# Scan block and top-2 mixture of experts: stage 1 in chunks of 512 tokens, and fp16 halves made from gathered rows

## The chip, the cores and the metric

The kernel runs on one core of a Trainium2 chip. The metric is the device time of one execution in microseconds (us).

## The reference, cut to what matters

```python
x                                            # (8, 512, 256) fp32, 4096 tokens
ah = tanh(a)
y[t] = ah * y[t-1] + b * x[t]                # along the 512 positions, per channel
x = layernorm(x + y @ w_out.T + b_out)
logits = x @ router_w.T                      # 8 experts
top_w, top_i = top_k(softmax(logits), 2);  top_w /= sum(top_w)
h = gelu(einsum('nc,ech->enh', x, w1))       # w1: (8, 256, 1024)
y = einsum('enh,ehc->enc', h, w2)            # w2: (8, 1024, 256)
x = layernorm(x + einsum('ne,enc->nc', comb, y))
```

`comb` holds the two weights of a token at its two experts and 0 elsewhere. The kernel computes only the two chosen experts of each token.

## The kernel before, in words

Every engine has a program of its own and they meet at semaphores. Where a piece of work is pipelined, `skewed` (L28) writes out for one engine a loop over steps: in step s a stage with lag l works on item s - l, and the order of the list is the order on the engine. A stage with lag None runs in the first steps only and gets the step's number. On DVE `link` makes each small operation wait for the one before.

**Stage 1** takes 16 chunks of 256 tokens, two for each of the 8 sequences. SP loads a chunk in a ring of four. PE transposes it (`transpose_x`, L520), ACT multiplies by b (`scale_b`, L644), DVE runs the recurrence (`scan`, L766), PE multiplies by w_out (`project`, L530), POOL adds x and b_out ahead (`residual`, L442), DVE adds that (`add`, L779) and takes the statistics (L786, L793). ACT takes the square root (`deviation`, L654), DVE inverts and normalises (`normalise`, L805). The normalised rows, scaled by 2048, are stored as fp32 in xs_rows. ACT makes their fp16 high half (`high_part`, L662), POOL the low half (`low_part`, L448), and both go to xh_rows. PE transposes the normalised rows again (L541), ACT copies them, PE makes the logits (L551). All the while SP loads the weights, 1 MB a matrix, and ACT squares them (`square`, L632) for a common scale of each of w1 and w2.

**Routing** is mostly DVE: softmax and the two best experts for all 4096 tokens at once (L848 to L869), ranks by two PE matmuls and a scan (L872), the slot of each choice in a list sorted by expert and padded to tiles of 256 (L876 to L900). The one-hot tables (L908 to L911, two halves) and 64 PE matmuls (L584) turn the slots into three index lists: gather row, weight row, scatter row (L948 to L960). Between, `sqm` and a POOL reduction give the weight scales (L461, L919 to L928). The route weights go out to w_rows.

**Expert stage.** Each tile of 256 slots belongs to one expert, and every fp32 product is made of three fp16 matmuls. For a tile POOL issues two gathers of fp16 rows (L472), two gathers of weights (L483) and, three steps later, two scatters that add into xs_rows (L493). SP transposes the gathered rows by DMA (L383). PE does `up` (48 matmuls, L603 to L605) and, a step later, `down` (48 matmuls, L621 to L623). ACT does `gelu` (L724) and `copy_y` (L732), DVE splits the gelu into two fp16 halves (`split`, L975: L981 and L983 four times). In the first steps ACT also makes the high half of an expert's two weight matrices (`split_high`, L719, 2 x 128x2048) and DVE the low half (`split_low`, L942). ACT starts with experts 0 and 1 ahead of the loop.

**End.** SP loads the summed rows back, eight times 512 KB, two in flight at a time (L387 to L393). DVE takes statistics, ACT and POOL apply them, SP stores, two in flight and behind the last load (L395 to L401).

## Time and profile before

| | |
|---|---|
| median of 3 runs | 582.56 us (581.01 to 583.95) |
| the profiled execution: its time, its span | 581.6 us, 579.9 us |
| busy: PE, DVE, POOL, ACT | 464.1, 338.4, 340.9, 247.8 us |
| chain that ended last: PE, DVE, DMA, POOL, issue | 59%, 18%, 6%, 5%, 5% |
| mean granted PE clock of the execution | 0.905 |
| read from HBM, written | 35.17 MB, 22.32 MB |

The span is the time from the first to the last recorded instruction of this one execution; its own device time is 1.7 us longer. The chain is followed back from the last instruction through whatever released each step. Busy shares are averages over three stages of different kinds.

### The profile page before, as it was taken

What the parts mean: (1) busy time and instruction counts of PE and PEld (TensorE: products, weight loads), DVE (VectorE), ACT (ScalarE), POOL (GpSimd) and SP (SyncE); (2) the same over time, 40 slices, a digit from 0 to 9 for tenths busy, and PEclk for the clock granted to TensorE, in tenths of its full rate; (3) what the DMA queues carried; (4) which work ended last, traced back from release to release, by engine and by line L of the source; (5) the groups of instructions that cost most, each with busy time, mean ns of one, the idle gap of its engine ahead of it and who ended that gap; (6) DMA issues with size and microseconds to landing.
All of it is one profiled execution on the core that took longest, in us unless ns stands there. A gap on an engine that the chain in (4) does not pass through costs nothing.

```text
span 579.9 us, 12792 instructions
## 1 busy us (share of the span) xinstructions
PE 464.1 (80%) x3913; PEld 407.7 (70%) x3914; DVE 338.4 (58%) x617; ACT 247.8 (43%) x387; POOL 340.9 (59%) x279
## 2 busy tenths in 40 slices
PE   3878877051399989999999999999999999999100
PEld 2666657041288878888888888888888888888100
DVE  1899996898199975535436345354453543633082
ACT  2365466945086753333233243332432323323154
POOL 6244545115718888767766767677676676755233
PEclk9998897555599999999999999999999999999655
DMA  4877959900422453534545445454463444642578
GB/s 132 303 224 217 295 192 372 351 1 2 91 55 39 63 84 71 93 68 74 75 72 81 72 75 80 72 79 66 72 89 66 76 77 72 84 64 22 100 214 305
DMA packets 88794, 67.28 MB, mean 116 GB/s; under 512 B 45688, under 2 KB 84416, under 8 KB 88768
## 3 DMA queue, kind: packets, MB, share of 16 engines
q1 hardware_dynamic: 62544, 38.84, 24.5%
q0 software_dynamic: 16128, 18.93, 21.8%
q10 hardware_dynamic: 10096, 9.19, 4.7%
q8 instruction: 14, 0.23, 0.2%
q14 instruction: 12, 0.10, 0.1%
HBM read 35.17 MB, written 22.32 MB: 99 GB/s over the span
## 4 chain that ended last, share of the span: by engine, by line
PE 59%; DVE 18%; DMA 6%; POOL 5%; issue 5%; ACT 2%; ACTq 1%; SPq 1%; DVEq 0%; POOLq 0%
PE bank L603 10%; PE bank L604 10%; PE bank L605 10%; PE bank L623 9%; PE bank L622 9%; PE bank L621 9%; DVE wbuf L813 5%; DVE arena L774 3%; POOL arena L472 3%; DVE stats L790 2%; POOL xs_rows L493 2%; DMA arena<-arena 2%; DVE fstats L994 2%; DMA xs_rows<-arena,idx 1%; DMA arena<-xh_rows,idx 1%
## 5 line engine op out<-in xcount | busy, mean ns | idle before, releaser
L603 PE MATMUL bank<-arena,wbuf 128*128 128x256 f16 x576 | 158.0, 274 | 24.1 <-DMA arena<-arena 23.2
L981 DVE TENSOR_SCALAR arena<-arena,hs 128x512 f16<-128x512 f32 x144 | 71.0, 493 | 172.1 <-ACT arena L729 169.1
L493 POOL DMA_INDIRECT xs_rows<-arena,idx x72 | 120.5, 1674 | 80.1 <-ACT arena L738 61.7
L604 PE MATMUL bank<-arena,wbuf 128*128 128x256 f16 x576 | 158.0, 274 | 0.0
L605 PE MATMUL bank<-arena,wbuf 128*128 128x256 f16 x576 | 157.9, 274 | 0.0
L621 PE MATMUL bank<-wbuf,arena 128*128 x576 | 157.0, 273 | 1.0 <-ACT arena L738 1.0
L622 PE MATMUL bank<-wbuf,arena 128*128 x576 | 157.0, 273 | 0.0
L623 PE MATMUL bank<-wbuf,arena 128*128 x576 | 157.0, 273 | 0.0
L729 ACT ACTIVATE arena<-bank,unz 128x512 f32<-128x512 f32 x144 | 98.8, 688 | 94.1 <-PE bank L605 93.4
L983 DVE SCALAR_TENSOR_TENSOR arena<-arena,hs 128x512 f16<-128x512 f32 x144 | 108.3, 752 | 5.1
L472 POOL DMA_INDIRECT arena<-xh_rows,idx x72 | 80.3, 1116 | 35.1 <-issue 33.6
L483 POOL DMA_INDIRECT wsl<-w_rows,idx x72 | 81.2, 1128 | 21.9 <-issue 21.6
L738 ACT ACTIVATE arena<-bank,wsl 128x256 f32<-128x256 f32 x72 | 30.2, 470 | 149.5 <-PE bank L623 149.5
L603 PEld LDWEIGHTS bank<-arena,wbuf 128*128 x576 | 56.7, 98 | 32.5 <-issue 25.6
L621 PEld LDWEIGHTS bank<-wbuf,arena 128*128 128x128 f16 x576 | 56.4, 98 | 7.8 <-issue 1.3
L605 PEld LDWEIGHTS bank<-arena,wbuf 128*128 x576 | 56.7, 98 | 6.9
L604 PEld LDWEIGHTS bank<-arena,wbuf 128*128 x576 | 56.7, 98 | 6.8
L622 PEld LDWEIGHTS bank<-wbuf,arena 128*128 128x128 f16 x576 | 56.4, 98 | 6.6
L623 PEld LDWEIGHTS bank<-wbuf,arena 128*128 128x128 f16 x576 | 56.4, 98 | 6.5
L450 POOL TENSOR_TENSOR wbuf<-wbuf 128x512 f16<-128x512 f32 x16 | 18.9, 1178 | 45.0 <-ACT wbuf L666 45.0
L537 PE MATMUL bank<-wbuf,arena 128*128 128x256 f32 x128 | 36.5, 435 | 7.7 <-DVE arena L774 7.7
L942 DVE SCALAR_TENSOR_TENSOR wbuf<-wbuf,ws 128x2048 f16<-128x2048 f32 x16 | 36.8, 2342 | 1.4 <-ACT wbuf L719 1.4
(144 smaller groups left out, 424.3 us busy)
## 6 DMA issues: line engine op xcount, KB each, us to landing
wbuf<-L_ffn_w SPq DMA_DIRECT2D x16, 1024.0 KB, 6.6
xs_rows<-wbuf ACTq DMA_DIRECT2D x17, 256.0 KB, 5.8
wbuf<-L_attn_x SPq DMA_DIRECT2D x16, 256.0 KB, 3.8
xh_rows<-wbuf ACTq DMA_DIRECT2D x16, 256.0 KB, 6.5
wbuf<-xs_rows SPq DMA_DIRECT2D x8, 512.0 KB, 4.7
out<-wbuf SPq DMA_DIRECT2D x8, 512.0 KB, 3.2
arena<-xh_rows,idx POOLq DMA_INDIRECT x72, 2.8
arena<-arena SPq DMA_TRANSPOSE x72
```

The lines of the kernel that those rows point to most:

```text
L472: nc.gpsimd.indirect_dma_start(out=xg[u][:, q, :], out_offset=None, in_=xh_rows, in_offset=column(0, j, q)).then_inc(xg_loaded[u], 16)
L483: nc.gpsimd.indirect_dma_start(out=wsl[u][:, q:q + 1], out_offset=None, in_=w_rows, in_offset=column(1, j, q)).then_inc(wsl_loaded[u], 16)
L493: nc.gpsimd.indirect_dma_start(out=xs_rows, out_offset=column(2, j, q), in_=ys[u][:, q, :], in_offset=None, compute_op=ALU.add).then_inc(y ...
L603: pe.matmul(o, w_hi, x_hi, start=(dc == 0), stop=False)
L604: pe.matmul(o, w_hi, x_lo, start=False, stop=False)
L605: last = pe.matmul(o, w_lo, x_hi, start=False, stop=(dc == DC - 1))
L621: pe.matmul(o, hh[u][:, hc, c], w_hi, start=(hc == 0), stop=False)
L622: pe.matmul(o, hh[u][:, hc, c], w_lo, start=False, stop=False)
L623: last = pe.matmul(o, hl[u][:, hc, c], w_hi, start=False, stop=(hc == HC - 1))
L729: act.activation(g[:, q, :], bank[q][:, :], ACT.Gelu, scale=unz[:, 0:1]).then_inc(gelu_done, 1)
L981: dve.tensor_scalar(hi, g[:, q, :], hs[:, 0:1], None, ALU.mult).then_inc(hh_done, 1)
L983: dve.scalar_tensor_tensor(out=lo, in0=g[:, q, :], scalar=hs[:, 0:1], in1=hi, op0=ALU.mult, op1=ALU.subtract).then_inc(h_ready, 1)
```

## The change

**Stage 1** takes 8 chunks of 512 tokens, a sequence each. A partition now holds four neighbouring tokens. b is folded into w_out (`w_aug`), which also gets the router's 8 columns behind it: router_w with its mean taken off, times w_out. PE transposes x, ACT copies it with b_out added (`copy_xT`), and PE adds x itself and its logits to the projection, as fp32 matmuls with an identity and the router's rows (`r_aug`). DVE scans straight from PSUM with the decay broadcast. ACT normalises, with a shift and a scale; DVE scales the 8 logits. Nothing is stored in fp16, and POOL has no work in the chunks.

PE and the orders of ACT and DVE in stage 1:

```diff
+            def project(c):
+                u = c % 2
+                for i in range(FT):
+                    o = quad[:, i, 0:DE]
+                    if c >= 1:
+                        pe.wait_ge(norm_done, FT * (c - 1) + i + 1)
+                    if i == 0:
+                        pe.wait_ge(scan_done, 2 * c + 1)
+                        pe.wait_ge(xT_copied, 2 * c + 2)
+                    pe.matmul(o, y[u][:, 0, i::FT], w_aug[:, 0, :], start=True, stop=False)
+                    pe.matmul(o[:, 0:P + E], xT[u][:, 0, i, :], r_aug[:, 0, :], start=False, stop=False)
+                    pe.matmul(o[:, P:DE], xT[u][:, 1, i, :], r_aug[:, 1, :], start=False, stop=False)
+                    if i == 0:
+                        pe.wait_ge(scan_done, 2 * c + 2)
+                    pe.matmul(o, y[u][:, 1, i::FT], w_aug[:, 1, :], start=False, stop=True).then_inc(res_done, 1)
...
-            skewed(pe, NCH, [(0, transpose_x), (2, project), (4, transpose_xs), (5, logits)], unroll=RING)
...
+            for c in range(B):
+                project(c)
+                if c + 2 < B:
+                    transpose_x(c + 2)
```

```diff
+            def copy_xT(c):
+                u = c % 2
+                if c >= 2:
+                    act.wait_ge(res_done, FT * (c - 1))
...
+                    act.wait_ge(xT_done, 2 * c + dc + 1)
+                    act.activation(xT[u][:, dc, :, :], bank[2 * u + dc].rearrange("p (q i) -> p i q", i=FT),
+                                   ACT.Identity, bias=ab[:, 2, dc:dc + 1]).then_inc(xT_copied, 1)
...
+            def normalise(c, h):
+                u = c % 2
...
+                act.wait_ge(scaled, 2 * c + h + 1)
+                for i in (2 * h, 2 * h + 1):
+                    act.activation(xs[c % SR][:, i, :].rearrange("p (c q) -> p c q", c=DC), res_of(i), ACT.Identity,
+                                   bias=shift[u][:, i:i + 1], scale=rstd[u][:, i:i + 1]).then_inc(norm_done, 1)
...
-            skewed(act, NCH, [(3, deviation), (0, scale_b), (4, high_part), (4, copy_xsT), (5, store_x),
-                              (5, square_w1)], unroll=RING)
...
+            for c in range(B):
+                deviation(c, 0)
+                normalise(c, 0)
+                if c < B - 1:
+                    square(0, c, w1_loaded)
+                deviation(c, 1)
+                normalise(c, 1)
+                if c + 2 < B:
+                    copy_xT(c + 2)
+                store_xs(c)
```

```diff
-            skewed(dve, NCH, [(1, scan), (3, invert), (2, add), (3, normalise), (2, statistics), (2, aggregate)],
-                   unroll=RING)
...
+            def scan(c, dc):
+                u = c % 2
+                dve.wait_ge(xT_copied, 2 * c + dc + 1)
+                if c >= 2:
+                    dve.wait_ge(res_done, FT * (c - 1))
+                dve.tensor_tensor_scan(out=y[u][:, dc, :], data0=th[:, dc:dc + 1].to_broadcast([P, S]),
+                                       data1=bank[2 * u + dc][:, :], initial=0.0, op0=ALU.mult, op1=ALU.add
+                                       ).then_inc(scan_done, 1)
...
+            for c in range(B):
+                if c + 1 < B:
+                    scan(c + 1, 0)
+                statistics(c, 0)
+                if c + 1 < B:
+                    scan(c + 1, 1)
+                scales(c, 0)
+                statistics(c, 1)
+                scales(c, 1)
+                if c % 2 == 1:
+                    choose((c - 1) * FT)
```

On ACT, stage 1 before, one step of the loop (its stages belong to different chunks):

```order
L659 ACTIVATE std<-mv,eps 128x2
L650 ACTIVATE arena<-bank,ab 128x256 x2
L666 ACTIVATE wbuf<-wbuf 128x2x256
L682 ACTIVATE arena<-bank 128x512
L670 DMA xs_rows<-wbuf 128x2x256
L674 DMA xh_rows<-wbuf 128x2x512
L636 ACTIVATE wbuf,sq<-wbuf 128x2048
```

and after, one chunk:

```order
L598 ACTIVATE std<-mv,eps 128x2
L606 ACTIVATE arena<-quad,shift,rstd 128x256 x2
L583 ACTIVATE wbuf,sq<-wbuf 128x2048
L598 ACTIVATE std<-mv,eps 128x2
L606 ACTIVATE arena<-quad,shift,rstd 128x256 x2
L592 ACTIVATE arena<-bank,ab 128x512 x2
L611 DMA xs_rows<-arena 128x1024
```

L598 is the square root, L606 the normalisation, L583 the square of an expert's weights, L592 the copy of x^T. The normalisation moved here from DVE, and the square stands between the halves of a chunk.

**Routing.** The choice of experts is made on 1024 tokens at a time inside stage 1 (`choose`, after chunks 1, 3, 5 and 7) from the logits themselves, with DVE's maximum of eight. Softmax is replaced by the difference of the two best logits. The scan over tiles comes ahead of the rank matmuls. One signed number a slot comes out of one PSUM bank instead of two numbers out of two. The weight scale comes from a sum of squares by PE, and w1's scale and the expert table are made between the two halves of the one-hot tables.

```diff
             dve.wait_ge(rank_done, 1)
-            link(dve.tensor_tensor_scan(out=incl[:, :, :].rearrange("p e t -> p (e t)"),
-                                        data0=keep[:, :, :].rearrange("p e t -> p (e t)"),
-                                        data1=bank[4][:, 0:E * NT],
-                                        initial=0.0, op0=ALU.mult, op1=ALU.add))
-            link(dve.tensor_copy(cnt[:, :], incl[:, :, NT - 1]))
-
...
+            cnt = bank[3][:, E * NT:E * NT + E]
+            ranks = bank[3][:, 0:E * NT].rearrange("p (e t) -> p e t", e=E)
+            link(dve.tensor_tensor(few, tile_k[:, :, :], cnt.unsqueeze(2).to_broadcast([P, E, NT // 2]), ALU.is_lt))
...
+            link(dve.scalar_tensor_tensor(out=slot, in0=base[:, :].unsqueeze(2).to_broadcast([P, E, NT]),
+                                          scalar=float(SL), in1=ranks, op0=ALU.mult, op1=ALU.add))
+            for k in range(K):
+                last = dve.tensor_tensor(prod[:, k], oh12[:, k], slot.rearrange("p e t -> p t e"), ALU.mult)
+            link(last)
+            with nc.allow_low_precision(reason="one whole number below 2 ** 14 and zeros"):
+                link(dve.tensor_reduce(sli[:, :, :], prod, AX.X, ALU.add))
...
+            dve.wait_ge(consts_made, 2)
+            for r in range(SR):
+                dve.wait_ge(xs_stored[r], 16 * (B // SR))
```

**Expert stage.** The rows are gathered as fp32 from xs_rows, ACT makes their fp16 high half (`xhi`) and DVE the low half (`xlo`), two new stages of each tile. The scatters add into a copy of xs_rows, acc_rows, which SP makes by one DMA of 4 MB.

```diff
             def gather(j, u, half):
                 if j >= 2:
-                    pool.wait_ge(xgT_ready[u], 32 * half)
+                    pool.wait_ge(xg_ready, j - 1)
                 for q in range(SUB):
                     nc.gpsimd.indirect_dma_start(
-                        out=xg[u][:, q, :], out_offset=None, in_=xh_rows, in_offset=column(0, j, q)
-                        ).then_inc(xg_loaded[u], 16)
-
+                        out=xgf[u][:, q, :], out_offset=None, in_=xs_rows, in_offset=column(0, j, q)
+                        ).then_inc(xgf_loaded[u], 16)
...
             def scatter(j, u, half):
+                if j == 0:
+                    pool.wait_ge(acc_copied, 16)
+                    pool.wait_ge(dump_ready, 16)
...
-                        out=xs_rows, out_offset=column(2, j, q),
+                        out=acc_rows, out_offset=column(2, j, q),
```

```diff
+            def xhi(j, u, half):
+                act.wait_ge(xgf_loaded[u], 32 * (half + 1))
+                if later(j):
+                    apart(act, xgT_ready[u], 32 * half)
+                act.activation(xg[u][:, :, 0:D], xgf[u], ACT.Copy, scale=XS).then_inc(xhi_done, 1)
...
-            split_high(1)
+            def split_highs(s):
+                if s:
+                    for m in range(2):
+                        split_high(m, s)
...
-            skewed(act, NJ, [(0, gelu), (None, lambda s: split_high(s + 2)), (1, copy_y)], first=E - 2,
+            skewed(act, NJ, [(0, xhi), (1, gelu), (None, split_highs), (2, copy_y)], first=E,
                    last=LAST, there=tiles_used(act))
```

```diff
+                    weight_scale(0)
+                    dve.tensor_scalar(unz[:, :], pow2[:, 0:1], 1.0 / (S_TOP * XS), None, ALU.mult)
+                    dve.tensor_scalar(hs[:, :], ipow2[:, 0:1], S_TOP / 16, None, ALU.mult)
+                    link(dve.tensor_tensor(endt[:, :], base[:, :], nt[:, :], ALU.add))
+                    dve.tensor_scalar(used[:, :], endt[0:1, E - 1:E], float(NJ - LAST), None, ALU.max)
+                    link(dve.tensor_tensor(past[:, :, :], iota_j[0:1, :, :],
+                                           endt[0:1, :].unsqueeze(1).to_broadcast([1, NJ, E]), ALU.is_ge))
+                    link(dve.tensor_reduce(expf[:, :], past[:, :, :], AX.X, ALU.add))
+                    dve.tensor_scalar(expert[:, 0:NJ], expf[:, :], float(E - 1), None, ALU.min
+                                      ).then_inc(tables_ready, 1)
+
...
+            def xlo(j, u, half):
+                dve.wait_ge(xhi_done, j + 1)
+                dve.scalar_tensor_tensor(out=xg[u][:, :, D:2 * D], in0=xgf[u], scalar=XS, in1=xg[u][:, :, 0:D],
+                                         op0=ALU.mult, op1=ALU.subtract).then_inc(xg_ready, 1)
...
-            skewed(dve, NJ, [(1, split), (None, lambda s: split_low(s + 1))], first=E - 1,
-                   last=LAST, there=tiles_used(dve))
...
+            def split_lows(s):
+                if s == 0:
+                    split_low(1, 0)
+                else:
+                    for m in range(2):
+                        split_low(m, s)
+
+            skewed(dve, NJ, [(0, xlo), (None, split_lows), (1, split)], first=E, last=LAST, there=tiles_used(dve))
```

On DVE, the first steps of the expert stage before, from the low weight parts ahead of the loop:

```order
L942 SCALAR_TENSOR_TENSOR wbuf<-wbuf,ws 128x2048 x2
L322 TENSOR_LOAD used
L322 ISA x2
L942 SCALAR_TENSOR_TENSOR wbuf<-wbuf,ws 128x2048 x2
L981 TENSOR_SCALAR arena<-arena,hs 128x512
L983 SCALAR_TENSOR_TENSOR arena<-arena,hs 128x512
...
L942 SCALAR_TENSOR_TENSOR wbuf<-wbuf,ws 128x2048 x2
```

and after:

```order
L308 TENSOR_LOAD used
L308 ISA x2
L911 SCALAR_TENSOR_TENSOR arena<-desk,arena 128x2x256
L878 SCALAR_TENSOR_TENSOR wbuf<-wbuf,ws 128x2048
L911 SCALAR_TENSOR_TENSOR arena<-desk,arena 128x2x256
L878 SCALAR_TENSOR_TENSOR wbuf<-wbuf,ws 128x2048 x2
L921 TENSOR_SCALAR arena<-arena,hs 128x512
L923 SCALAR_TENSOR_TENSOR arena<-arena,hs 128x512
...
L911 SCALAR_TENSOR_TENSOR arena<-desk,arena 128x2x256
```

L911 is `xlo`, L942 and L878 a low weight part, L981 with L983 and L921 with L923 a quarter of the split of gelu. Before, the low parts of experts 0 and 1 stand ahead of the split of tile 0, and those of expert 2 behind it. After, `xlo` of tiles 0 and 1 has come in, those of expert 1 stand directly ahead of the split of tile 0, and so on for each step to expert 7.

**End.** ACT issues the eight loads at once, SP only stores, and neither waits for the transfer two before it.

```diff
-            def load_f(c, u, half):
-                if later(c):
...
-                             of[:, bass.ds(c * FT, FT), :]).then_inc(f_stored[u], 16)
-
-            sp.wait_ge(all_added, 1)
-            skewed(sp, NF, [(0, load_f)], first=NF)
-            skewed(sp, NF, [(0, store_f)], first=NF)
-            for u in range(2):
...
+            act.wait_ge(all_added, 1)
+            for c in range(B):
+                act.dma_start(rf[:, c * FT:(c + 1) * FT, :], acc_c[c]).then_inc(f_loaded[c], 16)
```

## Rows read from the trace of the kernel before

**Rows 1.** Table by stages (us): each engine's busy time, granted PE clock, DMA share, GB/s
```profile
15.30:97.00 81.70, 64.03 (x352) 52.24 (x352) 75.53 (x158) 44.73 (x89) 32.93 (x27) 0.94 0.80 260
...
207.00:538.70 331.70, 330.34 (x3022) 295.12 (x3019) 158.23 (x250) 115.09 (x188) 230.91 (x187) 1.00 0.46 73
```

**Rows 2.** Groups by line and form: count | busy us, mean ns | idle before, releaser
```profile
L603 PE MATMUL bank<-arena,wbuf 128*128 128x256 f16 x576 | 158.0, 274 | 24.1 <-DMA arena<-arena 23.2 <-issue 0.9
...
L983 DVE SCALAR_TENSOR_TENSOR arena<-arena,hs 128x512 f16<-128x512 f32 x144 | 108.3, 752 | 5.1
L729 ACT ACTIVATE arena<-bank,unz 128x512 f32<-128x512 f32 x144 | 98.8, 688 | 94.1 <-PE bank L605 93.4 <-DVE arena L983 0.6
...
L636 ACT ACTIVATE wbuf<-wbuf 128x2048 bf16<-128x2048 f32 x12 | 22.9, 1908 | 1.3 <-POOL wbuf L450 0.6
...
L650 ACT ACTIVATE arena<-bank,ab 128x256 f32<-128x256 f32 x32 | 13.1, 462 | 2.2 <-PE bank L526 1.3 <-DVE arena L774 0.9
```

**Rows 3.** Timeline of stage 1's beginning, all engines: start us, us, engine, line
```profile
9.46 1.28 ACT L695 ACT_TABLE_LOAD   x1 [9.46 <-DMA wbuf<-L_attn_b_out]
...
22.75 0.72 DVE L813 TENSOR_SCALAR wbuf<-arena,mv,rstd 128x256 f32<-128x256 f32 x2
...
26.39 2.36 DVE L813 TENSOR_SCALAR wbuf<-arena,mv,rstd 128x256 f32<-128x256 f32 x2
```

**Rows 4.** Timeline of DVE in the routing
```profile
111.54 0.69 DVE L872 TENSOR_TENSOR_SCAN incl<-keep,bank 128x256 f32<-128x256 f32 x1 [0.70 <-PE bank L578]
...
113.32 0.17 DVE L883 TENSOR_TENSOR_SCAN endt<-one_e,nt 128x8 f32<-128x8 f32 x1
...
117.74 1.46 DVE L908 TENSOR_TENSOR arena<-arena,slj 128x2496 f16<-128x2496 f16 x1
...
122.89 1.45 DVE L908 TENSOR_TENSOR arena<-arena,slj 128x2496 f16<-128x2496 f16 x1
...
133.00 0.24 DVE L948 COPY v<-bank 128x78 f32<-128x78 f32 x1 [2.73 <-PE bank L584]
```

**Rows 5.** Timelines around the first gather, and of a later gather: POOL, DVE, SP
```profile
137.16 9.59 POOL L472 DMA_INDIRECT arena<-xh_rows,idx  x1 [12.58 <-issue]
...
136.45 9.12 DVE L942 SCALAR_TENSOR_TENSOR wbuf<-wbuf,ws 128x2048 f16<-128x2048 f32 x4
...
149.88 5.58 SPq L383 DMA_TRANSPOSE arena<-arena  x4
...
183.85 2.55 POOL L472 DMA_INDIRECT arena<-xh_rows,idx  x1 [0.30 <-issue]
```

**Rows 6.** Timeline of ACT and DVE in the first expert steps
```profile
162.35 3.88 ACT L719 ACTIVATE wbuf<-wbuf,ws 128x2048 f16<-128x2048 f32 x2
...
164.37 4.62 DVE L942 SCALAR_TENSOR_TENSOR wbuf<-wbuf,ws 128x2048 f16<-128x2048 f32 x2 [0.61 <-ACT wbuf L719]
...
173.64 4.61 DVE L942 SCALAR_TENSOR_TENSOR wbuf<-wbuf,ws 128x2048 f16<-128x2048 f32 x2
```

**Rows 7.** Timeline of one later tile: PE's weight loads, POOL, SP
```profile
353.87 0.10 PEld L603 LDWEIGHTS bank<-arena,wbuf 128*128 x1
...
355.99 1.62 POOL L493 DMA_INDIRECT xs_rows<-arena,idx  x1 [1.60 <-ACT arena L738]
...
356.44 23.52 SPq L383 DMA_TRANSPOSE arena<-arena  x6
...
364.35 0.10 PEld L603 LDWEIGHTS bank<-arena,wbuf 128*128 x1
```

**Rows 8.** Chain of waits, 195 to 230 us: the transposes of one tile
```profile
201.27 1.21 SPq L383
202.52 3.91 DMA arena<-arena
```

**Rows 9.** Timeline of the end: ACT's last outputs, SP's last store
```profile
569.95 3.06 ACT L756 ACTIVATE wbuf<-wbuf,fshift,frstd 128x256 f32<-128x256 f32 x6
...
576.46 0.37 SPq L400 DMA_DIRECT2D out<-wbuf  x1
```

More of the change, by code:

```diff
@@ new lines, in split_high @@
+            def split_high(m, e):
+                if e:
+                    act.wait_ge(w_ready, 2 * (e - 1) + m + 1)
+                act.activation(w16(m, e, 0, WE), wbuf[m][:, e + 1, :], ACT.Copy, scale=ws[:, m:m + 1]
+                               ).then_inc(whi_done, 1)
+            square(0, E - 1, w1_loaded)
+            square(1, 0, w2_loaded)
+            act.wait_ge(gap_done, 1)
+            act.activation(gap[:, :], gap[:, :], ACT.Exp).then_inc(exp_done, 1)
+            for e in range(1, E):
+                square(1, e, w2_loaded)
```

895 lines of the change are left out of this document (400 added, 495 removed).

## The prediction

> **What bounds the kernel now.** I read the time by stages first, since the busy shares of the whole span mix three kinds of work. The table of windows [rows 1] cuts the span at the first projection (15.3), the last normalisation of stage 1 (97.0), the finished indices (135.2), the first expert matmul (154.2) and the last one (538.7). From 207 on PE is busy 330.3 of 331.7 us at the full clock: no other engine matters there. 36 tiles ran (576 matmuls a line at 16 a tile [rows 2]). A tile begins with up's weight load at 353.87 and the next at 364.35 [rows 7], 10.48 us. 36 of them are 377.3, the stage took 384.5. So what can be won is in the 154.2 us ahead of it, the few us of its start-up, and the 41.2 behind it.
>
> Stage 1 runs on DVE: 75.5 busy of 81.7 us [rows 1], 5.1 us for each of 16 chunks of 256 tokens. Two normalisations on DVE take 0.72 us together when POOL is idle and 2.36 beside a POOL addition [rows 3]. Then DVE works alone through the routing.
>
> **Stage 1: its last normalisation at 97.0 moves to 88.5.** The small loads land at 9.46 [rows 3]. Behind them stand on ACT a table load (1.28 [rows 3]), tanh, two copies of x^T (0.6 each, somewhat under L729's 0.69 for as large a tile out of PSUM [rows 2]) and nine small copies, with PE between them: I count 5 us to the parameters at 14.5, 3 to the first residual tiles, and 7.2 for chunk 0's statistics, scan, scales, square and normalisations: 24.7.
>
> A chunk is now 512 tokens, and its halves pass between DVE and ACT in a fixed order (the order rows of ACT). From one chunk's last normalisation: copy of x^T 0.6; scan 1.22 (8 columns take 0.17 and 256 take 0.69 [rows 4], 2.06 ns a column); statistics of half 0, 1.1; second scan 1.22, which hides the square root; scales 0.5; two normalisations on ACT 0.9 (0.46 each, as L650 [rows 2]), beside which DVE has the statistics of half 1. Then ACT squares an expert's weights, 1.91 [rows 2] and 0.19 to read the sum. Only behind that come the square root of half 1, 0.3, scales 0.5 and normalisations 0.9: **9.35 us**. Every second chunk DVE also chooses experts: 8 maxima at 0.1 and 10 operations of 64 elements, which I estimate at 0.23 (8 elements take 0.17 [rows 4]) each, 3.2 us, of which 1.4 reach the next scan. So 24.7 + 6 x 9.35 + 3 x 1.4 = 85.0, and 3.5 for the last chunk, which has no scan, copy or square in it. **-8.5 us.** The residual and the logits folded into PE I cost at nothing: 24 fp32 matmuls a chunk at the 0.18 us that one takes now (64.0 us for 352 [rows 1]) are 4.4, under 9.35 at either clock level. If PE needed more, each us above would cost 7. Loads: 260 GB/s carried more bytes in this stage [rows 1]; nothing. Bounds of the term: the scan at 0.96 (half its slope) or 1.38 (twice its 256 columns), -4 to +2.5, and 2 either way for the start.
>
> **Routing: 38.2 becomes 27.7.** From the last scales, 0.9 ahead of the last normalisation: choosing 3.2; scan and ranks 1.7; the slot chain 4.0, by the same operations less the copy, two additions and casts that go. So one-hots start 8.9 behind the last scales; now they start 20.7 behind the last normalisation (117.74 [rows 4]). DVE now also awaits the stores of xs, issued 7 us earlier: hidden. One half's one-hots take 5.15 (117.74 to 122.89). Between the halves now stand the weight scale and the expert table, 15 small operations, 3.0 us, which lay behind them in PE's shadow. Then 5.15 again, the last matmuls 4.95 (to 133.00 [rows 4]) and the first indices 1.45. 8.9 + 5.15 + 3.0 + 5.15 + 4.95 + 1.45 = 28.6 from the scales, 27.7 from the last normalisation. **-10.5.** ACT's squares of w2 end some 22 us behind it, hidden. The copy of 4 MB from xs_rows to acc_rows stands ahead of the route weights and the transposes in SP's queue; it is hidden unless it takes over 25 us.
>
> **Indices to first expert matmul: 19.0 becomes 19.1.** The first gather took 9.59 us [rows 5]; the others take about 0.95. Four weight splits on DVE ran beside it (136.45 to 145.57). A later gather beside two of them took 2.55 and ended at 186.40, 0.9 behind the boundary between the two. The first one let three boundaries pass, so something of its own held it till past 143.3, over 6.1 us. Bounds: 0.95 and 9.59. I take 8.4, nearer to the row of the same instruction, since one split stands beside it now, not four. With 1.9 to start, the second gather issued at 10.6 and 2.7 to land it is 13.3; new are the fp16 half on ACT (0.6) and the rest on DVE (0.75, as L983 [rows 2]); transposes 4.3 (149.88 to the first matmul at 154.2 [rows 5]): 19.1.
> The Trainium skill (GPSIMD Engine Reference, Instruction dispatch) says that the first call of a freshly loaded kernel also pays about 6 us for loading its code; by that page's figure, as an estimate, the sum would be 1.4 us less.
>
> **Expert stage: +12.9.** Here the change costs. Before, DVE split tile s-1 and then the low parts of expert s+1, whose high parts were long there. Now the order rows of DVE show the low parts of expert s ahead of the split of tile s-1, and ACT makes the high parts of expert s only behind the gelu of tile s-1. A loop closes: gelu to first high part 2.02 (162.35 to 164.37); two low parts 4.6; the split of a tile 4.7 (169.0 to 173.64 [rows 6]); last gelu 0.69 [rows 2]: **12.05 us** a step, against 10.48. It is paid for experts 1 to 7. With PE's order: gelu of tile 0 ends 8.25 behind the first matmul; six steps later, at 80.6, the split of tile 6 needs 11.3 more; rows of tile 8, 0.75, and transposes 5.1 (1.21 and 3.91 [rows 8]) let tile 8 start at 97.7. 57 half tiles of 5.24 and 1.0 us of wait in the drain give 397.4, for 384.5. Bounds: 0, if PE is never late, and +20, if it also meets its lower clock level in the gaps.
> Behind expert 7 nothing of this is left. The steps on gathered rows stay in each tile, yet beside work: rows land at 356.4 and the tile is due at 364.35 [rows 7], and transposes take 5.1: 0.6 + 0.75 leaves 1.4 of 2.8 us. ACT's gelu waits 1.5 us behind it and catches up in the tile.
>
> **End: -3.3.** Loads and stores went two at a time and all stores stood on SP behind the loads; the last was issued at 576.46, though ACT finished at 573.01 [rows 9]. Now loads are on ACT's queue, stores on SP's, without that wait: 573.0 and 3.5 to land. Bounds 0 and -5, as both directions then share the DMA engines.
>
> **Sum.** -8.5 - 10.5 + 0.1 + 12.9 - 3.3 = -9.3: a span of 570.6 for 579.9. The profiled execution took 581.6, 1.7 more than its span and 1.0 under the median of 582.56. Predicted: **572.3 us**; my case's own range is 562 to 580.
>
> **The rivals.** *The weight splits don't bind*: for it, the stage lost only 7 us to all causes before; against it, the order rows. It takes off the 12.9: 559.4. *Stage 1 gains nothing*, because ACT and DVE wait for one another more than I count or loads are late: for it, the DMA share there was 0.80 [rows 1]; against it, DVE is rid of 1.6 us of slowed normalisation in each 256 tokens. 572.3 + 8.5 = 580.8. *POOL becomes the bound of the expert stage, slower than before*: POOL idles 1.60 us a tile [rows 7]. A gather beside splits took 1.6 us more [rows 5]. If the new DVE operation, which reads two SBUF tensors, holds POOL's six DMA instructions up like this, it decides from 1.6 us a tile on: one of six delayed costs nothing, two so delayed 1.6 in each of 28 tiles without weight work, 45 us: 617; the end changes sign against before at 0.4 us a tile. Against it: DVE did four such operations a tile already.
> The Trainium skill (SBUF — State Buffer, Who interferes with whom) has such a DVE instruction block a GpSimd one that reads SBUF; the slowed normalisations agree that the two engines hold each other up.
>
> **How the numbers follow.** Forecast 0.62, splits don't bind 0.13, stage 1 gains nothing 0.14, POOL bound 0.11. 554 to 583 takes in the first two and most of the third, with the bounds on their far side. A measurement tells about 0.5% (2.9 us) from no change. Faster by more: 0.60 + 0.13 + 0.05 = 0.78; within it 0.11; slower 0.11.
>
> **What would show it.** Last normalisation near 88.5 and 9.35 to 10.8 us between chunks; one-hots starting 8 to 10 us behind the last scales; first expert matmul at 135; seven steps of 12 us with PE waiting for DVE's split or the transposes, then no PE gap; the last store issued within 0.5 us of the last output. A first matmul after 145, or PE gaps in later tiles, would make the prediction wrong.

## The result and the profile after

The changed kernel takes 573.87 us (median of 4 runs, 572.17 to 574.74), the one before 582.88 beside it: a ratio of 0.9859, 95% interval 0.9833 to 0.9884. Predicted: 572.3 us, range 554 to 583. The profiled execution has a span of 570.2 us; 570.6 was the sum of the prediction.

The stages as in [rows 1], cut at the first projection, last normalisation, finished indices, first expert matmul, start of tile 8 and end of the last expert matmul; columns as there:

```profile
18.30:93.80 75.50, 61.85 (x304) 56.02 (x304) 46.26 (x190) 42.93 (x78) 4.19 (x1) 0.95 0.69 245
93.80:120.80 27.00, 11.09 (x71) 10.21 (x71) 20.33 (x51) 21.38 (x22) 0.00 (x0) 0.50 0.60 214
...
133.40:232.20 98.80, 84.22 (x720) 71.08 (x720) 74.73 (x86) 58.71 (x69) 64.97 (x44) 0.96 0.34 59
232.20:532.70 300.50, 299.29 (x2736) 267.14 (x2736) 151.53 (x251) 109.69 (x195) 209.36 (x166) 1.00 0.44 72
```

DVE had 75.5 busy us of 81.7 in stage 1 [rows 1], now 46.3 of 75.5: no engine is full there any more; the busiest is PE with 61.9. From tile 8 on PE is again busy nearly all the time.

The beginning of stage 1 (timeline: start us, us, engine, line), which answers to [rows 3], with the first of the last two parts of the parameters (L635):

```profile
13.07 0.20 ACT L620 ACTIVATE th<-ab 128x2 f32<-128x2 f32 x1 [8.36 <-DMA wbuf<-L_attn_w_out]
...
17.96 0.27 ACT L635 ACTIVATE wbuf<-quad,ab 128x8 f32<-128x8 f32 x1 [2.30 <-PE quad L507]
```

ACT in one chunk, from its first square root to the next chunk's, and ahead of it the first square root of the chunk before:

```profile
62.14 0.30 ACT L598 ACTIVATE std<-mv,eps 128x2 f32<-128x2 f32 x1 [2.95 <-DVE mv L753]
...
71.06 0.30 ACT L598 ACTIVATE std<-mv,eps 128x2 f32<-128x2 f32 x1 [1.65 <-DVE mv L753]
72.56 1.02 ACT L606 ACTIVATE arena<-quad,shift,rstd 128x256 f32<-128x256 f32 x2 [1.20 <-DVE desk L762]
73.47 1.91 ACT L583 ACTIVATE wbuf<-wbuf 128x2048 bf16<-128x2048 f32 x1
...
75.37 0.29 ACT L598 ACTIVATE std<-mv,eps 128x2 f32<-128x2 f32 x1
76.17 1.02 ACT L606 ACTIVATE arena<-quad,shift,rstd 128x256 f32<-128x256 f32 x2 [0.51 <-DVE desk L762]
...
81.28 0.30 ACT L598 ACTIVATE std<-mv,eps 128x2 f32<-128x2 f32 x1 [2.94 <-DVE mv L753]
```

L598 is the square root, L606 two normalisations, L583 the square of a weight matrix. The cycle is 10.2 us here, a chunk with `choose`; 8.9 without (62.14 to 71.06). In the last chunk DVE's statistics wait for PE, whose tiles follow one another there without a gap (L484 is the first matmul of a tile). The last two rows are windows with columns as in [rows 1], the first of them PE's first tile:

```profile
88.23 0.43 DVE L750 BATCH_NORM_STATS2 stats<-quad 128x6 f32<-128x256 f32 x1 [1.24 <-PE quad L489]
...
91.23 0.43 DVE L750 BATCH_NORM_STATS2 stats<-quad 128x6 f32<-128x256 f32 x1 [1.00 <-PE quad L489]
...
83.39 1.27 PE L484 MATMUL quad<-wbuf,arena 128*128 128x264 f32 x2 [3.23 <-ACT wbuf L606]
...
86.24 0.91 PE L484 MATMUL quad<-wbuf,arena 128*128 128x264 f32 x2
...
90.46 0.73 PE L489 MATMUL quad<-wbuf,arena 128*128 128x264 f32 x2
...
83.39:86.24 2.85, 2.85 (x8) 2.45 (x9) 0.55 (x5) 2.48 (x4) 0.00 (x0) 0.51 0.01 3
86.24:91.20 4.96, 4.95 (x25) 4.43 (x23) 2.06 (x10) 2.34 (x5) 0.00 (x0) 0.94 0.26 106
```

DVE in the routing, answering to [rows 4]: the two halves' one-hots, then the first operation on the found slots.

```profile
101.52 1.46 DVE L859 TENSOR_TENSOR arena<-arena,slj 128x2496 f16<-128x2496 f16 x1
...
109.28 1.44 DVE L859 TENSOR_TENSOR arena<-arena,slj 128x2496 f16<-128x2496 f16 x1
...
119.35 0.24 DVE L884 TENSOR_SCALAR va<-bank 128x78 int32<-128x78 int32 x1 [4.94 <-PE bank L533]
```

Indices to the first matmul, answering to [rows 5]: POOL's first gather, DVE's low part beside it, SP's first transposes, PE's first weight load.

```profile
122.53 2.16 POOL L421 DMA_INDIRECT desk<-xs_rows,idx  x1 [46.15 <-issue]
...
121.27 2.35 DVE L878 SCALAR_TENSOR_TENSOR wbuf<-wbuf,ws 128x2048 f16<-128x2048 f32 x1
...
129.32 6.14 SPq L357 DMA_TRANSPOSE arena<-arena  x3
...
133.40 0.11 PEld L550 LDWEIGHTS bank<-arena,wbuf 128*128 x1 [13.87 <-issue]
```

The first gather takes 2.16 us, not 9.59. The first expert steps, answering to [rows 6]: ACT's high parts of experts 1 and 2, DVE's low parts, and POOL from the scatter of a later step on.

```profile
141.69 3.88 ACT L655 ACTIVATE wbuf<-wbuf,ws 128x2048 f16<-128x2048 f32 x2
...
153.75 3.88 ACT L655 ACTIVATE wbuf<-wbuf,ws 128x2048 f16<-128x2048 f32 x2
...
143.72 4.62 DVE L878 SCALAR_TENSOR_TENSOR wbuf<-wbuf,ws 128x2048 f16<-128x2048 f32 x2 [9.54 <-ACT wbuf L655]
...
155.77 4.61 DVE L878 SCALAR_TENSOR_TENSOR wbuf<-wbuf,ws 128x2048 f16<-128x2048 f32 x2 [2.10 <-ACT wbuf L655]
...
184.22 2.80 POOL L443 DMA_INDIRECT acc_rows<-arena,idx  x1 [0.30 <-issue]
...
193.35 2.75 POOL L421 DMA_INDIRECT desk<-xs_rows,idx  x1 [0.30 <-issue]
196.40 2.80 POOL L443 DMA_INDIRECT acc_rows<-arena,idx  x1 [0.30 <-issue]
```

High and low parts come 12.05 us apart here; the next distance is 12.8 us, and all later ones are 12.2. But from 173 to 231 us POOL isn't idle either, apart from 0.3 us between two DMAs: one scatter takes 2.80 and a gather 2.75 beside the low parts, and its round is 12.18 us (184.22 to 196.40). A later tile, answering to [rows 7]:

```profile
358.17 0.10 PEld L550 LDWEIGHTS bank<-arena,wbuf 128*128 x1
...
360.18 1.63 POOL L443 DMA_INDIRECT acc_rows<-arena,idx  x1 [1.82 <-ACT arena L691]
...
360.26 0.63 ACT L675 ACTIVATE arena<-desk 128x512 f16<-128x512 f32 x1 [0.86 <-DMA desk<-xs_rows,idx]
...
368.65 0.10 PEld L550 LDWEIGHTS bank<-arena,wbuf 128*128 x1
```

10.48 us from tile to tile; POOL is idle 1.82 of them (1.60 [rows 7]). The end, answering to [rows 9]: ACT's last outputs, SP's last store, how long the eight stores take to land, and the instruction that closes POOL's program (a view by source line: count, ns, start):

```profile
561.28 3.04 ACT L716 ACTIVATE wbuf<-wbuf,shift,rstd 128x256 f32<-128x256 f32 x6
...
564.35 0.33 SPq L366 DMA_DIRECT2D out<-wbuf  x1
...
DMA to landing us min/median/max: 2.6/2.9/6.0
...
L104 POOLq DRAIN  x1: 8156/8156/8156, 561.8 to 561.8; - x1
```

The last store is issued 0.03 us behind the last output (564.32) and lands 2.6 us later. The span ends 3.2 us behind that, with POOL's closing instruction, which runs from 561.8 to 570.0.

### The profile page after: what moved, and what is told of

Its sections match the earlier page's. It is cut to its first block, busy times and chain, and to the rows that moved or that the text cites. A ratio compares the mean times of both kernels' runs of the same rounds, so it can differ in the third digit from the quotient of the medians.

```text
span 570.2 us, 12481 instructions
## 1 busy us (share of the span) xinstructions
PE 463.2 (81%) x3861; PEld 410.4 (72%) x3862; DVE 320.1 (56%) x680; ACT 256.4 (45%) x412; POOL 302.6 (53%) x250
## 4 chain that ended last, share of the span: by engine, by line
PE 59%; DVE 13%; ACT 8%; DMA 7%; POOL 6%; issue 5%; SPq 1%; ACTq 1%; POOLq 0%; DVEq 0%
PE bank L550 10%; PE bank L551 9%; PE bank L552 9%; PE quad L569 9%; PE quad L570 9%; PE quad L571 9%; POOL acc_rows L443 3%; ACT wbuf L583 2%; DMA acc_rows<-arena,idx 2%; DVE arena L740 2%; POOL desk L421 2%; ACT wbuf L716 2%; DMA wbuf<-L_attn_w_out 2%; DMA arena<-arena 2%; DVE wbuf L878 2%
## 5 line engine op out<-in xcount | busy, mean ns | idle before, releaser
L443 POOL DMA_INDIRECT acc_rows<-arena,idx x72 | 127.3, 1768 | 84.7 <-ACT arena L691 66.6
L569 PE MATMUL quad<-wbuf,arena 128*128 x576 | 157.1, 273 | 3.4 <-DVE arena L923 2.4
L570 PE MATMUL quad<-wbuf,arena 128*128 x576 | 157.1, 273 | 0.0
L571 PE MATMUL quad<-wbuf,arena 128*128 x576 | 157.0, 273 | 0.0
L421 POOL DMA_INDIRECT desk<-xs_rows,idx x72 | 76.8, 1066 | 67.8 <-issue 67.8
L682 ACT ACTIVATE arena<-bank,unz 128x512 f32<-128x512 f32 x144 | 93.4, 682 | 42.0 <-PE bank L552 28.6
L923 DVE SCALAR_TENSOR_TENSOR arena<-arena,hs 128x512 f16<-128x512 f32 x144 | 108.6, 754 | 5.1
L911 DVE SCALAR_TENSOR_TENSOR arena<-desk,arena 128x512 f16<-128x512 f32 x36 | 24.8, 689 | 135.8 <-ACT arena L675 135.8
L431 POOL DMA_INDIRECT wsl<-w_rows,idx x72 | 79.1, 1098 | 25.9 <-issue 21.6
L691 ACT ACTIVATE arena<-quad,wsl 128x256 f32<-128x256 f32 x72 | 30.1, 469 | 136.8 <-PE quad L571 136.8
L921 DVE TENSOR_SCALAR arena<-arena,hs 128x512 f16<-128x512 f32 x144 | 72.6, 504 | 3.9 <-ACT arena L682 3.6
L569 PEld LDWEIGHTS quad<-wbuf,arena 128*128 128x128 f16 x576 | 56.3, 98 | 11.7 <-issue 4.8
L570 PEld LDWEIGHTS quad<-wbuf,arena 128*128 128x128 f16 x576 | 56.3, 98 | 6.8
L571 PEld LDWEIGHTS quad<-wbuf,arena 128*128 128x128 f16 x576 | 56.4, 98 | 6.4
L878 DVE SCALAR_TENSOR_TENSOR wbuf<-wbuf,ws 128x2048 f16<-128x2048 f32 x16 | 37.0, 2348 | 22.8 <-ACT wbuf L655 22.8
L675 ACT ACTIVATE arena<-desk 128x512 f16<-128x512 f32 x36 | 22.7, 629 | 57.5 <-DMA desk<-xs_rows,idx 57.5
## 6 DMA issues: line engine op xcount, KB each, us to landing
wbuf<-L_ffn_w SPq DMA_DIRECT2D x16, 1024.0 KB, 10.4
```

The lines of the kernel that those rows point to most:

```text
L421: nc.gpsimd.indirect_dma_start(out=xgf[u][:, q, :], out_offset=None, in_=xs_rows, in_offset=column(0, j, q)).then_inc(xgf_loaded[u], 16)
L431: nc.gpsimd.indirect_dma_start(out=wsl[u][:, q:q + 1], out_offset=None, in_=w_rows, in_offset=column(1, j, q)).then_inc(wsl_loaded[u], 16)
L443: nc.gpsimd.indirect_dma_start(out=acc_rows, out_offset=column(2, j, q), in_=ys[u][:, q, :], in_offset=None, compute_op=ALU.add).then_inc( ...
L569: pe.matmul(o, hh[u][:, hc, c], w_hi, start=(hc == 0), stop=False)
L570: pe.matmul(o, hh[u][:, hc, c], w_lo, start=False, stop=False)
L571: last = pe.matmul(o, hl[u][:, hc, c], w_hi, start=False, stop=(hc == HC - 1))
```

## The experiments

All but three start from the changed kernel and edit one thing: the last two put the parts together, and one leaves the route weights out on top of the first edit. A run whose result is given as a span was executed once; the others five or six times. Ratios are to the kernel before, run beside each; the changed kernel's is 0.9859, so 0.0017 is 1 us. "Tile 8" is the start of its first weight load, counted from the first expert matmul, read from the timelines of weight loads (98.8 in the changed kernel: 232.24 less 133.40; 84.4 before).

### The old order of the weight parts

```diff
-            skewed(dve, NJ, [(0, xlo), (None, split_lows), (1, split)], first=E, last=LAST, there=tiles_used(dve))
+            skewed(dve, NJ, [(0, xlo), (None, split_lows), (1, split), (None, next_lows)], first=E, last=LAST,
+                   there=tiles_used(dve))
```

`split_lows` keeps experts 0 and 1, `next_lows` makes expert s+1, and ACT's `split_highs` too.

> The changed kernel with the old order in the expert stage: the weight parts of expert s+1 are made one step ahead of their tile and behind the split of tile s-1 (only those of expert 1 stay ahead of the split of tile 0). My theory, that the loop gelu, high parts, low parts, split, gelu sets the step: the first split starts some 4 us earlier and steps of tiles 2 to 8 take 10.5 us instead of 12.2, so tile 8 starts 84 to 88 us behind the first expert matmul instead of 98.8, and the time is 560 to 563 us (573.9 less 11 to 14). Rival, that POOL sets the step: it has no idle time from 184.2 to 232 in the changed kernel, since its scatters and one gather stretch beside the low weight parts; these parts stay in each step, so the steps stay near 12.2 us, and only the first split's 4 us are won: 568 to 571 us.

Measured: 563.48 us, ratio 0.970 (0.9684 to 0.9716), 9.2 us less, 2 short of the forecast's lower end; tile 8 at 87.5, 11.3 earlier. 1.3 of the rest was lost ahead of the first matmul (134.66). From tile 2 to 3 it is 10.4 us, but the next steps are 11.7, 11.5, 11.2, 13.0 and 10.6, 11.6 on average. POOL in one of them:

```profile
179.26 2.64 POOL L443 DMA_INDIRECT acc_rows<-arena,idx  x1 [0.30 <-issue]
...
190.81 2.64 POOL L443 DMA_INDIRECT acc_rows<-arena,idx  x1 [0.30 <-issue]
```

A round of 11.55 us without a gap. Both are right in part: the order costs 11.3 us up to tile 8, at the lower end of the forecast, and behind it POOL looks like a second bound, 1.1 us above PE's 10.48. The next two runs test that.

### The gathers of route weights left out

```diff
-            skewed(pool, NJ, [(0, gather), (3, scatter), (1, gather_w)], first=NJ - LAST, last=LAST, there=tiles)
+            skewed(pool, NJ, [(0, gather), (3, scatter)], first=NJ - LAST, last=LAST, there=tiles)
...
-                act.wait_ge(wsl_loaded[u], 32 * (half + 1))
```

Once in the changed kernel, once with the old order of the weight parts. These kernels leave out the product with the route weights, so their output isn't the reference's.

> The changed kernel without the gathers of route weights (POOL has four indirect DMAs a tile instead of six, and copy_y multiplies by 1.0: the route weights are left out). Theory, that DVE's order sets the steps of tiles 2 to 8: they stay at 12.0 to 12.1 us (12.18 in the changed kernel), tile 8 starts 98 behind the first matmul. Rival, that POOL sets them: they fall towards 10.5 to 11 us.

> The same omission (no gathers of route weights) in the kernel with the old order of the weight parts, whose steps from tile 4 to 7 took 11.5 us with POOL never idle. Theory, that POOL sets those steps: they fall to 10.5 us, tile 8 starts at 84 behind the first matmul instead of 87.5. Rival, that they are long for another reason (DVE, or the transposes): they stay at 11.5.

Measured: spans 568.4 and 550.9 us; tile 8 at 98.7 and at 83.7. POOL in a step of the first:

```profile
185.20 2.92 POOL L443 DMA_INDIRECT acc_rows<-arena,idx  x1 [4.50 <-ACT arena L690]
...
197.60 2.68 POOL L443 DMA_INDIRECT acc_rows<-arena,idx  x1 [4.72 <-ACT arena L690]
```

In the changed kernel POOL now idles 4.5 to 4.7 us a step (in the brackets), and the steps are no shorter: 12.4 us on average from tile 2 to 8, single ones between 10.7 and 13.7, against 12.2. DVE's order sets them without POOL's help. With the old order the omission brings 3.8 us up to tile 8 and steps of 10.5 to 10.6 us from tile 3 on: there POOL was the bound. (The span falls by 9.4 us; the rest lies ahead of the first matmul and behind the last one.) By these rows the two bounds, 12.05 and 11.55 us, lie 0.5 us apart, and taking away one shows the other.

### The start-up: loads behind the parameters

```diff
-            for c in range(XR):
+            load_x(0)
+            sp.wait_ge(small_loaded, 16 * 5)
+            for c in range(1, XR):
                 load_x(c)
```

> The changed kernel, but SP issues the loads of chunks 1 and 2 and of the first weights only when the small parameter loads have landed. Theory, that these loads crowd the small ones out (landed at 13.07 us, 9.46 in the kernel before) and everything in stage 1 hangs on them: the small loads land at 9.5 or before, the first normalisation ends at 26 to 27 instead of 30.1, all later times move by the same 3 to 4 us: 570 to 571 us. Rival, that stage 1 is bound by its loads (DMA share over 0.9 to 68 us): later loads are late instead, the last normalisation stays at 93 to 94, and the time stays 573.5 to 574.5 us.

Measured: 568.53 us, ratio 0.9787 (0.9766 to 0.9808), 4.2 us less. ACT's tanh, the first instruction that needs the small loads, and the last parameters:

```profile
5.85 0.20 ACT L622 ACTIVATE th<-ab 128x2 f32<-128x2 f32 x1 [1.15 <-DMA wbuf<-L_attn_w_out]
...
12.72 0.27 ACT L637 ACTIVATE wbuf<-quad,ab 128x8 f32<-128x8 f32 x1 [4.04 <-PE quad L509]
```

The small loads land at 5.85 instead of 13.07. Chunk 0's last normalisation ends at 24.8 (30.15 before this edit), the last one of the stage at 88.35, both 5.4 us earlier. So stage 1 isn't bound by its later loads. Of the 5.4 us, 4.9 are left at the first matmul and 3.8 at tile 8. That 24.8 is also the 24.7 of my forecast is chance: the loads land 3.6 us ahead of the 9.46 that it assumed, and the work behind them takes 3.7 us more than it allowed, in part because PE waits 1.6 us for chunk 1's rows ahead of the parameters.

### The square of the weights behind the chunk

```diff
                 normalise(c, 0)
-                if c < B - 1:
-                    square(0, c, w1_loaded)
                 deviation(c, 1)
...
                 store_xs(c)
+                if c < B - 1:
+                    square(0, c, w1_loaded)
```

> The changed kernel with ACT's square of a weight matrix moved from between the two halves of a chunk to behind the copy of x^T and the store. Theory, that the order of ACT sets the chunk's cycle of 8.9 and 10.15 us: DVE no longer waits 2.3 us for the second square root; a cycle falls by 1 to 2 us until PE (7.5 to 8.5 busy us a chunk) is the bound, the last normalisation comes 6 to 10 us earlier than 93.8: 564 to 568 us. Rival, that PE, or its wait for the PSUM tile that the normalisation frees, already sets the cycle: less than 2 us, 572 to 574 us.

Measured: 565.34 us, ratio 0.9722 (0.9704 to 0.9739), 8.0 us less. The last normalisation ends at 84.4, 9.4 earlier; a cycle is 7.0 us, or 8.3 with `choose`, for the same PE work. So ACT's order was the bound of a chunk, and the folded residual and logits cost nothing at 8.9. At 7.0 they no longer come free: PE is busy for the whole of such a cycle, so it is the next bound.

```profile
58.80:65.84 7.04, 7.04 (x41) 6.80 (x42) 4.86 (x16) 5.45 (x11) 0.01 (x1) 1.00 1.06 383
```

Some of it is lost later: from the first gather to the first expert matmul (125.97) 12.8 us pass, not 10.9. The transposes of tile 0 run beside the store of route weights, issued just ahead of them, whose second part takes 7.4 us to land here (5.8 in the changed kernel; the last row below is that of the store, L349). That it slows the transposes is argued, not tested alone:

```profile
116.83 1.01 SPq L349 DMA_DIRECT2D w_rows<-wab  x2
120.03 9.05 SPq L357 DMA_TRANSPOSE arena<-arena  x4
...
DMA to landing us min/median/max: 3.8/5.6/7.4
```

### The scale of w1 and the expert table behind the one-hots

```diff
-                if h == 0:
+                if h == 1:
                     weight_scale(0)
...
             last.then_inc(place_done, 1)
+            pe.wait_ge(ws_ready, 1)
             sum_squares(1)
```

> The changed kernel with the 15 small DVE operations (scale of w1, expert table) moved from between the two one-hot halves to behind the second, in the shadow of PE's last 32 placing matmuls. Theory, that all of DVE's work ahead of the second half counts in full: 2.7 us from 106.59 to 109.28 go, indices at 118.1 instead of 120.8, 571.0 to 571.5 us. Rival: the scale of w1 now comes at about 114.5, so the first weight's high part on ACT and its low part on DVE come later, and the first gather waits for the end of that low part or PE for the first weights: 0 to 1 us won, 573 to 574 us.

Measured: 570.82 us, ratio 0.9817 (0.9802 to 0.9831), 2.4 us less. The second half begins at 107.07 instead of 109.28, the first gather at 120.34 instead of 122.53: 2.2 of the 2.7 us. The gain in time, 2.4 us, is little more than the uncertainty of the two ratios (1.5 and 0.9 us).

### What held the first gather

Three more low parts beside it:

```diff
+            for spot in (hh[0], hh[1], hl[0]):
+                dve.scalar_tensor_tensor(out=flat(spot), in0=wbuf[0][:, 1, :], scalar=ws[:, 0:1],
+                                         in1=w16(0, 0, 0, WE), op0=ALU.mult, op1=ALU.subtract)
             split_low(0, 0)
```

> The changed kernel with three more DVE operations of the low part's form and size (2.35 us each) directly ahead of the first low part, written to places that are free then, so that four stand beside the first gather as in the kernel before. Question: what made the first gather take 9.59 us there and 2.16 here. Theory, that POOL is held up as long as DVE's run of such operations lasts: the gather again ends about 1.1 us behind the last of the four and takes 8.5 to 9.5 us. Rival, that the cost belonged to the gather itself (its first use) and is gone here for another reason: it takes 2 to 3.5 us, ending at a boundary between two of them. The whole span grows by about 7 us either way, since DVE's work is on the path (577 to 579).

```profile
123.72 2.16 POOL L421 DMA_INDIRECT desk<-xs_rows,idx  x1 [45.47 <-issue]
126.19 1.74 POOL L421 DMA_INDIRECT desk<-xs_rows,idx  x1 [0.30 <-issue]
128.23 1.94 POOL L421 DMA_INDIRECT desk<-xs_rows,idx  x1 [0.30 <-issue]
130.47 1.95 POOL L421 DMA_INDIRECT desk<-xs_rows,idx  x1 [0.30 <-issue]
```

2.16 us again (the span is 576.6): each gather ends about 1 us behind a boundary between two of DVE's operations, and the second to fourth, 0.95 to 0.98 us in the changed kernel, now take 1.7 to 2.0. The first theory is wrong. The reduction put back, early and late:

```diff
+            pool.wait_ge(both_ready, B // 2 + 1)
+            nc.gpsimd.partition_all_reduce(par[1][:, :], par[0][:, :], P, bass.bass_isa.ReduceOp.max
+                                           ).then_inc(par_done, 1)
```

(late: it waits for `onehot_ready`, 2).

> The changed kernel with the POOL reduction over partitions put back (on a scrap tile, when the ranks are known, its result unused). Theory of the rival cause, that after this reduction the first indirect DMA costs POOL several us again: the first gather takes 6 to 9 us with one low part beside it, and the first expert matmul comes 5 to 7 us later (575 to 577 us span). Theory, that only DVE's low parts hold it up: 2.2 us as in the changed kernel, span 570 to 571.

> As the run with the POOL reduction put back, but later: it starts when the second half's one-hots are ready (about 114.5), 8 us ahead of the first gather, where the kernel before had 14 us between them and the earlier run 25. Theory, that POOL needs some 22 us after such a reduction before it can issue an indirect DMA (in the kernel before the reduction ended at 124.57 and the first gather at 146.75): the first gather now ends at about 137, so takes 13 to 15 us, and the span is 582 to 585. Rival, that the 9.59 us had another cause: 2.2 us again, span 570 to 575.

```profile
114.66 0.38 POOL L419 PARTITION_ALL_REDUCE par<-par  x1 [38.06 <-DVE arena L870]
122.57 2.23 POOL L429 DMA_INDIRECT desk<-xs_rows,idx  x1 [7.52 <-issue]
```

2.23 us both times. (The spans, 574.5 and 573.2, are 4.3 and 3.0 us longer in other places.) Neither the low parts alone nor the reduction alone gives the 9.59 us. Both together, or a first gather of fp16 rows, wasn't tried; the cause of the 9.59 stays open.

### How much room the steps on gathered rows leave

```diff
                 dve.wait_ge(xhi_done, j + 1)
+                for k in range(4):
+                    dve.scalar_tensor_tensor(out=xg[u][:, :, D:2 * D], in0=xgf[u], scalar=XS,
+                                             in1=xg[u][:, :, 0:D], op0=ALU.mult, op1=ALU.subtract
+                                             ).then_inc(again, 1)
+                    dve.wait_ge(again, 4 * j + k + 1)
```

> The changed kernel with the low half of the gathered rows made five times in each tile (four more operations of 0.69 us, 2.8 us of DVE time, each beginning when the one before is done). In the changed kernel rows land at 360.2 and the transposes of the tile must be done at 368.65; that leaves about 1.5 us. Theory, that the new steps on gathered rows are hidden with a slack of 1.4 us: beyond it PE waits in every tile, 1.4 us or so in each of 26 tiles, 30 to 45 us in all (600 to 615 span). Rival, that gathers and DVE have room to run ahead: PE still never waits after tile 8, and the span grows by 0 to 5 us.

Measured: a span of 605.1 us, 34.9 more: 3.3 ahead of the first expert matmul, 10.4 in the steps up to tile 8 (109.2), 21 behind it, where every third tile or so now begins 1.5 to 4 us late (I had forecast 1.4 in each). The four operations take 2.9 us together, so the slack is under that: the steps on gathered rows are hidden, but not by much. In a late tile the chain runs through POOL, which issues the gathers of a tile behind two scatters and two gathers of route weights; then come the rows' landing, ACT, the five operations on DVE and the transposes.

### The parts together

All edits above that won time; besides, PE transposes chunk 1 behind the parameters' matmuls, SP issues the store of route weights behind the transposes of tile 0, and POOL gathers the route weights of the first tiles in one go ahead of the first scatter, so as to have less in each step:

```diff
+                for i in [j] if j == 0 or j >= EARLY else range(1, EARLY) if j == 1 else []:
```

> The changed kernel with all the edits that won time, and three more that follow from the traces: PE transposes chunk 1 behind the parameters' matmuls, not ahead of them; SP issues the small store of route weights (16-byte runs) behind the transposes of tile 0; POOL gathers the route weights of tiles 1 to 5 in one go in its idle time ahead of the first scatter, into buffers of their own. Theory, with the parts independent: start-up 5.4 and 2 more, square 9.4 less what comes back (8), one-hot block 2.3, old order of weight parts 11.3, POOL's floor 3.8, first matmul 1 to 2: about 34 us off a span of 570.2, so 536 and a time near 539 to 542 us. Rival: they overlap, since the square's 8 us were already partly lost behind the first gathers, and the loads of x bind stage 1 once its cycle is 7 us: 546 to 552 us.

Measured: 545.84 us, ratio 0.9396 (0.9373 to 0.9419), 4 to 7 us more than the theory. The first expert matmul is at 111.3 and its wait behind the first gather 10.7 us again; but tile 8 comes at 95, not 84. POOL's queue shows why:

```profile
122.33 2.67 POOL L439 DMA_INDIRECT wse<-w_rows,idx  x1 [0.30 <-issue]
...
140.21 0.94 POOL L427 DMA_INDIRECT desk<-xs_rows,idx  x1 [0.30 <-issue]
```

The gather of tile 3 (L427) stands behind ten gathers of route weights. In the last run the rows of tiles 0 to 3 go first, and only the route weights of these four tiles are taken ahead, eight gathers in a burst instead of ten:

```diff
+                if j == EARLY - 1:
+                    pool.wait_ge(w_stored, 16 * K)
+                    for i in range(EARLY):
```

> The combined kernel with the burst of route-weight gatherings changed: POOL first issues the gathers of tiles 0 to 3 and then the route weights of tiles 0 to 3 (eight indirect DMAs), not those of tiles 1 to 5 between the gathers of tiles 2 and 3. In the combined run the gather of tile 3 was issued at 140.21, 29 us behind the first expert matmul, because it stood behind that burst, and tiles 3 and 4 started 11 us late. Theory, that this queue position alone cost it: tile 8 starts 84 to 88 us behind the first expert matmul instead of 95, with the first matmul still near 111.3: 545.8 less 7 to 11 is 535 to 539 us. Rival, that scatter 0 or the first rows wait for something else in these steps: tile 8 at 92 to 95, 542 to 546 us.

Measured: **538.36 us**, ratio 0.9264 (0.9228 to 0.9299), 35 us under the changed kernel. Tile 8 is at 87.3; from tile 2 to 5 a step takes 10.5 to 10.6 us, the next three 12.0, 11.7 and 11.3, where POOL has its six DMAs again. The first matmul (113.7) came 2.4 us later in the profiled execution, so the new order and the shorter burst together are worth the 7.7 us by which tile 8 comes earlier behind it; the two weren't separated.

## Why the prediction was right, step by step

The time was right within 1.6 us, and that is luck: two terms were wrong by 5.3 and 6.5 us, with opposite signs. Right by mechanism and size were the routing and the expert stage; the end came out right by two smaller errors that cancel too.

1. **Stage 1: last normalisation at 93.8, forecast 88.5.** Three errors.
   - The start, +5.4: chunk 0's last normalisation ended at 30.15. I let the small loads land at 9.46 [rows 3] although the change puts 2.5 MB of loads beside them by 2.7 us; they landed at 13.07, which is 3.6 of the 5.4. The other 1.8 lie behind them: 17.1 us to that normalisation instead of 15.2, most of it in chunk 0's own statistics, scales, square and normalisations, 8.6 for 7.2.
   - The cycle, -3.0 in six cycles: 8.9 and 10.2 us for my 9.35 and 10.75. The scan took 1.2 us and `choose` 2.9, near the estimates.
   - The last chunk, +2.9: 6.4 us for 3.5. I left PE out of it. PE starts a tile only when the same tile of the chunk before is normalised; that was at 83.39, and the four tiles then took 7.8 us without a gap. The first took 2.85 us, the others 1.5 to 1.8: after 3.2 us of waiting PE was granted 0.51 of its clock, the lower level, for that tile. DVE's statistics wait 1.24 and 1.00 us for the tiles.

   That stage 1 hangs on ACT's and DVE's order and not on PE or loads was right for the cycles, and the moved square showed it.
2. **Routing: 27.0, forecast 27.7.** The one-hots began 8.8 us behind the last scales (8.9), a half took 5.07 (5.15), the block between 2.7 (3.0), the last matmuls 4.94 (4.95).
3. **Indices to first matmul: 12.6, forecast 19.1.** (The terms as written add up to 18.95.) The step that failed is "I take 8.4, nearer to the row of the same instruction": 2.16 measured. That something of the gather's own had held it was an inference from one row; the value lay near the lower bound. The other terms were right within 0.3 us each.
   The Trainium skill (GPSIMD Engine Reference, Instruction dispatch) gives about 6 us for the first call of a freshly loaded kernel. No row of the changed kernel or its variants shows that: the first gather is 1.2 us longer than a free one, as much as a boundary of DVE's low part explains.
4. **Expert stage: 399.3, forecast 397.4.** The first distance between two experts' weight parts is the loop's 12.05 us, the mean from tile 2 to 8 is 12.2; tile 8 came at 98.8 for 97.7, and 300.5 us follow for 299.7. What I left out: POOL's round grows to the same length, because DMAs of POOL stretch beside the low parts. My rival had put this down to `xlo`, in all tiles. It was the low weight parts, 2.35 us each, in seven steps. Beside the short operations of `xlo` and the split (0.69 and 0.75 us) POOL kept 1.82 us of idle time.
   The Trainium skill (SBUF — State Buffer, Who interferes with whom) has a DVE operation with two SBUF inputs contend with a GpSimd one that reads SBUF; the stretched DMAs agree with that in direction.
5. **End: 37.5, forecast 37.9.** Outputs were ready 31.6 us behind the last matmul instead of 34.3, and the last store was issued 0.03 us behind the last output instead of 3.45 [rows 9]. I had counted only the second. But I took the store's landing for the end of the span, and it no longer was: it came 2.6 us after the issue, and the span went on for 3.2 us with POOL's closing instruction. The direction was right, the total right by two errors that cancel; none of this was tested alone.

In sum +5.3 - 0.7 - 6.5 + 1.9 - 0.4 = -0.4 on a span of 570.6.

## What to carry to other kernels

When a change loads larger pieces earlier, ask which small load now lands last: here the loads of three chunks and a weight matrix held the whole stage up by 5.4 us, and one wait ahead of the later ones won 4.2 us. Where a loop over two engines' orders sets the step, look for the next bound before counting the whole gain: POOL's round stood 0.5 us behind and kept 4 of 15 us. Where work is cut out of the last item of a pipeline, ask which engine still has its full share there: here it was PE, at its lower clock. A single long row is no price for its instruction until another execution without its neighbours shows it.

## What the runs showed of the hardware

- On POOL an indirect gather takes 0.95 us with DVE idle, up to 1.3 on short operations, and 1.7 to 2.8 when it meets one of DVE's 2.35 us operations on two SBUF operands; a scatter takes 1.6 to 1.9 us, and 2.0 to 3.7 then. Such a DMA ends about its own free time behind the end of the operation that it met: a gather at 183.91 for an end at 183.10, a scatter at 187.02 for 185.35 (changed kernel).
- The closing instruction of POOL's program (DRAIN, L104) took 8.15 or 8.16 us in nine of the eleven executions with 216 indirect DMAs from the changed kernel on, 6.9 and 7.1 in the two combined kernels, and 5.62 and 5.63 in the two with 144. With 8.16 it ends 3.0 us behind the landing of the last store, and the span with it. What sets it wasn't tested.
- With the two 16 KB stores in 16-byte runs issued ahead of them, PE started 4.1 to 5.9 us behind the issue of tile 0's transposes (eleven executions); with the stores behind them 4.05 and 4.04 us in the two. The cause was not tested alone.
- The copy of 4 MB inside HBM landed 17.0 us after its issue at 96.93, ahead of the transposes (129.32), so it was hidden by the routing.
- TensorE was granted 0.50 (1.2 GHz) all through the routing and up to the first tile, though PE was busy 11.1 of 27.0 us there, and 0.95 in stage 1 (2.4 GHz is 1.00). There it fell to 0.51 after a wait of 3.2 us in the last chunk.
